# A new order for the hypergraph operator, a new end, and the first adjacency in two transfers

**Trace summary.** The page is one execution under the profiler, slowest core; times in us unless marked ns, Lnnn a source line. Parts: engine busy times, 40 slices in busy tenths (PEclk is TensorE's granted clock), DMA queues, the critical chain, the costliest instruction groups (busy, mean ns, idle before and its releaser), DMA issues.

```text
span 230.9 us, 3905 instructions; the slowest of 8 cores (229.2 to 230.9 us)
## 1 busy us (share of the span) xinstructions
PE 219.4 (95%) x1067; PEld 184.9 (80%) x1067; DVE 174.5 (76%) x395; ACT 111.6 (48%) x185; POOL 23.9 (10%) x42
## 2 busy tenths in 40 slices
PE   4999999999999999999999999999999999999960
PEld 3988888888888888888888888888888888888840
DVE  4276999897999689948757699948667688856881
ACT  2356979621425796812134796712125797302140
POOL 1000000000111230001022130001022230010221
PEclk9999999999999999999999999999999999999996
DMA  6999314100000008300400003000000012000017
GB/s 121 289 299 215 128 47 135 50 1 0 3 0 0 1 33 230 151 0 13 173 0 0 3 38 146 0 0 3 0 0 1 4 64 118 0 3 1 1 49 133
DMA packets 6213, 14.15 MB, mean 61 GB/s; under 512 B 560, under 2 KB 560, under 8 KB 5808
## 3 DMA queue, kind: packets, MB, share of 16 engines
q1 hardware_dynamic: 6192, 13.91, 20.8%
HBM read 9.71 MB, written 4.19 MB: 60 GB/s over the span
## 4 chain that ended last, share of the span: by engine, by line
PE 87%; DVE 4%; issue 2%; DMA 1%; ACT 1%; POOL 1%; DVEq 0%; POOLq 0%; ACTq 0%
PE p_main L383 12%; PE p_main L387 12%; PE p_main L382 12%; PE p_main L515 8%; PE p_main L517 8%; PE p_main L516 8%; PE p_at L374 6%; PE p_main L421 3%; PE p_stat L515 2%; PE p_stat L517 2%; PE p_stat L516 2%; DMA adjt_sb<-adjt 1%; DVE resid L907 1%; PE p_agg L477 1%; PE p_agg L475 1%
## 5 line engine op out<-in xcount | busy, mean ns | idle before, releaser
L382 PE MATMUL p_main<-ath,w1h 128*128 128x512 f32 x120 | 47.0, 391 | 0.0
L383 PE MATMUL p_main<-ath,w1l 128*128 128x512 f32 x120 | 46.7, 389 | 0.0
L387 PE MATMUL p_main<-atl,w1h 128*128 128x512 f32 x120 | 46.7, 389 | 0.0
L515 PE MATMUL p_main<-w2h,rh 128*128 128x512 f32 x96 | 38.6, 402 | 0.0
L517 PE MATMUL p_main<-w2h,rl 128*128 128x512 f32 x96 | 37.5, 390 | 0.0
L516 PE MATMUL p_main<-w2l,rh 128*128 128x512 f32 x96 | 37.4, 390 | 0.0
L988 DVE TENSOR_TENSOR rl<-rr,rh 128x512 fp32r<-128x512 f32 x32 | 22.0, 689 | 9.3 <-ACT rr L620 9.3
L688 ACT ACTIVATE yh<-centred,small 128x512 fp32r<-128x512 f32 x15 | 10.8, 720 | 33.5 <-POOL small L1105 17.9
L615 ACT ACTIVATE rh<-p_main,vectors_sb 128x512 fp32r<-128x512 f32 x32 | 21.8, 682 | 10.3 <-PE p_main L387 10.3
L387 PEld LDWEIGHTS p_main<-atl,w1h 128*128 128x128 f32 x120 | 22.5, 188 | 4.7
L383 PEld LDWEIGHTS p_main<-ath,w1l 128*128 128x128 f32 x120 | 22.5, 188 | 4.6
(11 more groups left out here) (158 smaller groups left out, 354.3 us busy)
## 6 DMA issues: line engine op xcount, KB each, us to landing
x_sb<-x SPq DMA_DIRECT2D x3, 1024.0 KB, 6.8
out<-t_sb SPq DMA_DIRECT2D x3, 1024.0 KB, 4.1
adjt_sb<-adjt SPq DMA_DIRECT2D x4, 256.0 KB, 3.2
x_sb<-x SPq DMA_DIRECT2D x4, 256.0 KB, 6.5
x_sb<-w2t SPq DMA_DIRECT2D x1, 1024.0 KB, 11.0
resid<-w1t SPq DMA_DIRECT2D x2, 512.0 KB, 11.9
t_sb<-w2t SPq DMA_DIRECT2D x1, 1024.0 KB, 9.3
out<-t_sb SPq DMA_DIRECT2D x4, 256.0 KB, 3.9
```

Of the source, the lines that this page charges most:

```text
L382: pe.matmul(p_main[ht % MAIN][:], w1h[:, dt, cols], ath[:, dt], start=dt == 0, stop=False)
L383: pe.matmul(p_main[ht % MAIN][:], w1l[:, dt, cols], ath[:, dt], start=False, stop=False)
L387: last = pe.matmul(p_main[ht % MAIN][:], w1h[:, dt, cols], atl[:, dt], start=False, stop=dt == DT - 1)
L515: pe.matmul(acc, rh[:, ht, rows], w2h[:, ht, piece.cols], start=ht == 0, stop=False)
```

**Old kernel.**

| what | before |
|---|---|
| time, median of 3 runs | 232.38 us (232.37 to 232.79) |
| the profiled execution's own time | 232.45 us |
| span of its slowest core (core 1) | 230.9 us (the eight: 229.2 to 230.9) |
| TensorE busy | 219.4 us, 95% |
| VectorE busy | 174.5 us, 76% |
| ScalarE busy | 111.6 us, 48% |
| GpSimd busy | 23.9 us, 10% |
| TensorE busy from 22 to 205 us | 183.0 of 183 us |
| TensorE busy from 0 to 12 us | 8.7 of 12 us |
| TensorE busy from 222 us on | 1.0 of 9 us |

**Task.**

```python
H = (adj != 0)                       # [128 graphs, 128 nodes, 128 edges]
w = adj[:, 0, :]                     # edge weights: first row of the adjacency
def hypergraph_conv(x, W, b):
    Dn = 1 / (H @ w)                 # per node, 0 where the sum is 0
    Be = 1 / H.sum(axis=1)           # per edge
    return Dn * (H @ (Be * (H.T @ (x @ W.T)))) + b
h = layer_norm(relu(hypergraph_conv(x, W1, b1)), gamma, beta)   # 512 -> 1024
y = hypergraph_conv(h, W2, b2) + x                              # 1024 -> 512
out = (t - mean(t)) / sqrt(var(t) + 1e-5)   where t = x + y     # over 512 features
```

**Change tried.** For batch 0 the products for the columns and rows of D are gone. The operator is scaled by 1/D on VectorE and transposed on TensorE, as in the other batches, and ScalarE copies it to `gt`. The first adjacency comes as two transfers of two graphs each, and VectorE starts on the first. Ten products with ones instead of four are put ahead on TensorE. In every batch the node sums and counts are read in another order. At the end the aggregation of the last graph's first half stands behind tile 5 instead of tile 3, VectorE's order is new, EPS is added within the statistics instead of behind them, and the last normalisation and store go in halves, the second store from ScalarE.

```diff
-            load_adj(0)
+            sp.dma_start(adjt_sb[:, halves[0]], adjt[0, :, halves[0]]).then_inc(adj_first_loaded, 16)
...
+            act.dma_start(adjt_sb[:, halves[1]], adjt[0, :, halves[1]]).then_inc(adj_loaded, 16)
             act.wait_ge(ones_ready, 1)
             act.activation(ones_r[:], ones[:], ACT.Copy).then_inc(ones_r_ready, 1)
             scale_edges(0)
-            copy_d_rows()
+            copy_gt(0)
...
-            keep_warm(4)
-            first_d_columns()
-            first_operator()
+            keep_warm(10)
+            operator(0)
             keep_warm(2)
+            pe.wait_ge(ident_ready, 1)
+            transpose_operator(0)
+            keep_warm(0)
             first_hidden()
...
+            def first_edge_scales():
...
+                dve.wait_ge(adj_first_loaded, 16)
+                dve.tensor_copy(beht_w[:, halves[0], P], adjt_sb[:, halves[0], 0]).then_inc(w_ready, 1)
+                compared(0)
+                compared(1)
+                dve.wait_ge(adj_loaded, 16)
+                dve.tensor_copy(beht_w[:, halves[1], P], adjt_sb[:, halves[1], 0]).then_inc(w_ready, 1)
+                compared(2)
+                guarded(0)
+                compared(3)
+                inverted(0)
+                guarded(1)
+                dve.wait_ge(be_steps, 2)
+                edges_scaled(0).then_inc(beht_graph_ready, 1)
+                inverted(1)
+                edges_scaled(1).then_inc(beht_first_ready, 1)
...
+                denominators(0)
+                inverse(0)
+                dve.wait_ge(d_steps, 4)
+                scaled(0)
+                denominators(1)
+                scaled(1).then_inc(g_first_ready, 1)
+                inverse(1)
+                dve.wait_ge(d_steps, 8)
+                scaled(2)
+                scaled(3).then_inc(g_last_ready, 1)
...
-        LATE_ADD = 5
+        LATE_ADD, LAST_HALF_AT = 5, 5
...
                     second, third, half, end = of_batch[1:]
+                    piece_statistics(second)
                     normalised_half(half)
-                    piece_statistics(second)
+                    graph_statistics(second)
+                    graph_variance(b, second.g)
                     add_residual(b, third)
-                    graph_statistics(second)
                     piece_statistics(third)
-                    graph_variance(b, second.g)
                     add_residual(b, half)
                     graph_statistics(third)
                     normalised_half(end)
                     graph_variance(b, third.g)
                     piece_statistics(half)
+                    guard_variance(half)
                     add_residual(b, end)
                     piece_statistics(end)
+                    dve.wait_ge(guarded, 1)
                     graph_statistics(end)
-                    graph_variance(b, end.g)
                     dve.wait_ge(rstd2_ready, GB * NB)
-                    dve.tensor_scalar(t_sb[:, end.g], t_sb[:, end.g], mean_var2[:, end.g, 0:1],
-                                      rstd2[:, end.g:end.g + 1], ALU.subtract, ALU.mult).then_inc(end_ready, 1)
+                    for piece in (half, end):
+                        dve.tensor_scalar(t_sb[:, end.g, piece.cols], t_sb[:, end.g, piece.cols],
+                                          mean_var2[:, end.g, 0:1], rstd2[:, end.g:end.g + 1],
+                                          ALU.subtract, ALU.mult).then_inc(end_ready, 1)
...
+            act.wait_ge(end_ready, 2)
+            act.dma_start(out[NB - 1, :, GB - 1, DI // 2:], t_sb[:, GB - 1, DI // 2:]).then_inc(stored, 16)
```

More of the change, by code:

```diff
@@ L111, in adj_resnorm_kernel @@
         beht_w = sb("beht_w", [P, GB, P + 2])
-        small = sb("small", [P, 14, GB])
+        small = sb("small", [P, 16, GB])
         g_sums = sb("g_sums", [P, 2, GB])
@@ L130, in adj_resnorm_kernel @@
         gt_halves = prep4[:, :HALF], stat4[:, :HALF]
-        d_columns = p_main[0][:, :GB]
-        d_rows = p_main[1][:].rearrange("p (g c) -> p g c", g=GB)
         p_fold = p_prep[:, :2 * GB * BLOCKS]
@@ L138, in adj_resnorm_kernel @@
         negmean1, msq1, var1, rstd1, shift1, vare2, rstd2, bias2 = (small[:, i] for i in range(6, 14))
+        dinv, counts = (small[:, i] for i in range(14, 16))
         t_flat, resid_flat = (t[:].rearrange("p g d -> p (g d)") for t in (t_sb, resid))
@@ L156, in adj_resnorm_kernel @@
         w1_first_loaded = [sem(f"w1_first_loaded{i}") for i in range(2)]
-        adj_loaded = sem("adj_loaded")
+        adj_loaded, adj_first_loaded = sem("adj_loaded"), sem("adj_first_loaded")
         stored = sem("stored")
@@ L171, in adj_resnorm_kernel @@
         s_done, gt_done, at_done = (sem(n) for n in ("s_done", "gt_done", "at_done"))
-        d_columns_done, d_rows_done, drec_ready, d_rows_ready = (
-            sem(n) for n in ("d_columns_done", "d_rows_done", "drec_ready", "d_rows_ready"))
         z_done, y_done, stats_done, agg_done = (
@@ L178, in adj_resnorm_kernel @@
             sem(n) for n in ("beht_last_ready", "gt_ready", "gth_ready", "ath_ready", "norm_ready"))
+        beht_graph_ready = sem("beht_graph_ready")
         rh_ready, r_ready, q_ready, yh_ready = (sem(n) for n in ("rh_ready", "r_ready", "q_ready", "yh_ready"))
@@ L189, in adj_resnorm_kernel @@
             sem(n) for n in ("centred_ready", "shift_steps", "ys_ready", "yl_ready", "resid_full", "t_ready"))
-        bns_ready, mean_var2_ready, vare2_ready, end_ready = (
-            sem(n) for n in ("bns_ready", "mean_var2_ready", "vare2_ready", "end_ready"))
+        bns_ready, mean_var2_ready, vare2_ready, guarded, end_ready = (
+            sem(n) for n in ("bns_ready", "mean_var2_ready", "vare2_ready", "guarded", "end_ready"))
         gtl_ready, sumsq_steps, rstd1_ready, rstd2_ready, bias2_ready = (
@@ L198, in adj_resnorm_kernel @@
         T_AT, FOLD_AT, BETA_AT, Y_AT, EARLY_BETA = (0, 5), (1, 3), (2, 2), ((2, 5), (3, 3)), 3
-        LATE_ADD = 5
-        FIRST_D_STEPS = 4
-        BE_STEPS, D_STEPS, VAR1_STEPS, SUM_STEPS = 2, 9, 6, HT - 1
+        LATE_ADD, LAST_HALF_AT = 5, 5
+        BE_STEPS, DREC_STEPS, D_STEPS, VAR1_STEPS, SUM_STEPS = 2, 9, 10, 6, HT - 1
         def summed(b, ht):
@@ L234, in load_adj @@
             def load_adj(b):
[L236 to L240, removed]
+                sp.wait_ge(ht_ready, GB * b)
+                sp.wait_ge(w_ready, b + 1)
                 sp.dma_start(adjt_sb[:], adjt[b]).then_inc(adj_loaded, 16)
@@ L296, in _ @@
                     sp.wait_ge(norm_ready, GB * (NB - 1) + g + 1)
+                    sp.dma_start(out[NB - 1, :, g], t_sb[:, g]).then_inc(stored, 16)
                 else:
                     sp.wait_ge(end_ready, 1)
-                sp.dma_start(out[NB - 1, :, g], t_sb[:, g]).then_inc(stored, 16)
-            sp.wait_ge(stored, 16 * (NB - 1 + GB))
+                    sp.dma_start(out[NB - 1, :, g, :DI // 2], t_sb[:, g, :DI // 2]).then_inc(stored, 16)
+            sp.wait_ge(stored, 16 * (NB + GB))
         @block.tensor
@@ L313, in operator @@
                     pe.wait_ge(ones_column_ready, 1)
-                pe.wait_ge(w_ready, b + 1)
+                pe.wait_ge(w_ready, b + 1 if b == 0 else b + 2)
                 if b > 1:
@@ L319, in operator @@
                 for half, ready in enumerate((beht_first_ready, beht_last_ready)):
-                    pe.wait_ge(ready, b + 1)
+                    if b == 0 and half == 1:
+                        pe.wait_ge(w_ready, 2)
+                    if b > 0 or half == 1:
+                        pe.wait_ge(ready, b + 1)
                     for i in range(HALF):
                         g = half * HALF + i
+                        if b == 0 and half == 0:
+                            pe.wait_ge((beht_graph_ready, ready)[i], 1)
                         last = pe.matmul(s_and_d[half][:, i], ht_sb[:, g], beht_w[:, g], start=True, stop=True)
                     last.then_inc(s_done, 1)
[L326 to L353, removed]
             def transpose_operator(b):
                 for half, ready in enumerate((g_first_ready, g_last_ready)):
-                    pe.wait_ge(ready, b)
+                    pe.wait_ge(ready, b + 1)
                     for g in range(HALF):
@@ L496, in between_terms @@
                     aggregate_y(b, of_batch[GB - 2])
-                if i == GB and ht == 3:
+                if i == GB and ht == LAST_HALF_AT:
                     aggregate_y(b, of_batch[GB - 1])
@@ L555, in scale_edges @@
             def scale_edges(b):
-                act.wait_ge(be_steps, BE_STEPS * (b + 1))
+                act.wait_ge(be_steps, BE_STEPS * (b + 1) + 2)
                 act.wait_ge(ht_ready, GB * (b + 1))
@@ L564, in scale_edges @@
                 last.then_inc(beht_last_ready, 1)
-            def copy_d_rows():
-                act.wait_ge(d_rows_done, 1)
-                act.activation(g_sb[:], d_rows, ACT.Copy).then_inc(d_rows_ready, 1)
             def scale_last_graphs(b):
```

(94 more changed lines are left out.)

**Effect.** The kernel now needs 0.85% less time.

The changed kernel takes 230.63 us (median of 4 runs, 230.16 to 230.78) where the kernel before took 232.50 us beside it: a ratio of 0.9915, 95% interval 0.9896 to 0.9933, so 1.9 us less. Run again later beside the last experiment it took 230.97 us against 232.40 us: 0.9948 (0.9930 to 0.9965). The change is faster in both sets; its size is 1.4 to 1.9 us.

A forecast was written before the change was run, and what follows sets the result against it. TensorE is never idle from 22 to 205 us, so only start and end can gain: 1.6 us before the x products plus 0.3 us at the end, 1.9 us in sum, gives 230.5 us, range 229.2 to 231.6 us.

The forecast's parts named there:

- The rate: Start of batch 0, TensorE: ten products with ones bring passes of 128 columns to the faster rate, about 0.4 us gained.
- The new operator order: Start of batch 0: takes out 1.94, 0.8 and 0.5 us; adds VectorE steps, two transposes and a copy, about 2.05 us.
- the products that spread 1/D: Start of batch 0, on the chain to the operator: their removal takes out 1.94 us.
- working graph by graph: Start of batch 0: working on half the adjacency brings the operator products another 0.5 us forward.
- VectorE's work between product and transpose: Start of batch 0: VectorE's added inverse and scaling cost about 1.1 us.
- ScalarE's copy: Start of batch 0: the added copy by ScalarE costs about 0.45 us.
- the end: Tail behind the last useful product: EPS, half stores and VectorE's new order together give 0.3 us.
- EPS within the statistics: Tail: adding EPS there takes out the step from 225.22 to 225.52 us, 0.3 us.
- half stores: Tail, last store: halving it should save about 0.3 us.
- VectorE's order: Tail: the new order puts two dependent steps ahead of the last half's normalisation, costing 0.3 us.
- What follows in batch 0 moves along: Batch 0 behind the start: later work shifts with the 1.6 us less before the x products.
- The strongest way to end slower: Ten slow products hold TensorE until 6.6 us, second adjacency half late, VectorE's order delays end: about 232.9 us; slower, chance 0.05.

The follow-up runs named there:

- the last experiment: Changed kernel with VectorE's old order of the last pieces and the first half's aggregation behind tile 3 again: 230.27 us, ratio 0.9918 to the kernel before.

**Why the time came out as predicted, and which steps did not.**

The forecast was 230.5 us and faster; the time was 230.63 us, and 230.97 us when run again, both within the range of 229.2 to 231.6 us. That the gain lies at the start held. Its parts did not all hold, and the total was met because errors of opposite sign met in it: that it came so close is in part luck.

**The main cause is the start of batch 0, and most of it is TensorE's rate there.** On the mean of the eight cores the first hidden product (the first product with W1) comes at 11.6 to 11.8 us instead of 13.5 us. With only the number of products with ones raised from four to ten in the old kernel, that product came at 12.04 us and the time fell from 232.32 to 231.37 us; with only that number put back to four in the changed kernel, the time rose from 230.97 to 231.91 us, nearly back to the old one (232.40 and 232.32 us beside them). So the rate is most of the lead at the first hidden product, and half to two thirds of the gain in time. In the old kernel TensorE stood still from 3.52 us to the first product for D at 5.37 us on its slowest core, and its passes of 128 columns still took 0.24 us at 8 to 10 us. Its timeline there:

```profile
1.47 2.05 PE L308 MATMUL p_agg<-ones 128*128 128x128 f32 x8 [1.47 <-DVE ones L956]
5.37 1.84 PE L330 MATMUL p_main<-adjt_sb,ht_sb 128*128 128x1 f32 x8 [1.85 <-DVE ht_sb L703]
```

Ten products with ones leave it hardly a gap, and the operator's passes run at about 0.15 to 0.18 us, the transposes at 0.2 us an instruction. On one core of the changed kernel's first profile and two of its second the first four passes still take 0.25 to 0.28 us; these cores have the latest first hidden products of their profiles.

**The rate was under-sized.** It was priced at about 0.4 us; putting four products back cost 0.71 to 0.95 us at the first hidden product and 0.94 us in the time, and in the old kernel ten products were worth 1.49 us there and 0.95 us in the time.

**The new operator order was over-sized, in part because its removed products were priced at the slow rate.** The forecast took out 1.94 us for the products that spread 1/D, 0.8 us for the sums D and 0.5 us for working graph by graph, put in about 2.05 us, and added the rate on top. At the slow rate that was fair: the changed kernel with four products has its first hidden product 1.0 us earlier than the old kernel (13.53 to 12.53 us). But with ten products in both, the new order's lead is 0.1 to 0.5 us (12.04 us against 11.58 to 11.97 us in four profiles with the new start), since the spreading takes 1.14 us and the product for D 0.80 us then. The two savings overlap: 1.49 us by the rate alone, 1.0 us by the order alone, 1.6 to 1.95 us by both. The steps put in were mis-sized too: VectorE's work between product and transpose, counted at 1.1 us, holds the chain of the slowest core for 2.41 us (6.75 to 9.16 us), as the last two graphs have to be scaled before the second transposes; ScalarE's copy, counted at 0.45 us, is not on that chain.

In the time the rest of the change is worth more than this lead. With ten products and the old end in both (the aggregation's place, VectorE's order, EPS and the store as before), the new start took 230.57 us and the old one 231.37 us: 0.80 us less, with intervals that lie apart. The two profiles show 0.1 us of it at the first hidden product and 0.3 us between the last projection and the last normalisation (11.25 us instead of 11.56 us); where the remainder comes from stays open.

**The two transfers of 128 KB are not what brings the operator forward.** The forecast gave 0.5 us to working graph by graph on half the adjacency. The operator products did start 1.1 to 1.3 us earlier in all, as counted (1.3 us), but with the adjacency in one transfer they start at 5.92 us, against 5.66 to 5.89 us with two and 6.93 us in the old kernel. The first hidden product moved by nothing that the profiles can show; in the time, 231.24 us against 230.97 us is not clear of the intervals. One reason is that the ten products with ones hold TensorE: when the changed kernel was run again the operand was ready 0.26 us earlier than with one transfer, but on four of eight cores the product waited 0.15 to 0.6 us for TensorE, and 0.10 us of the lead was left.

**The step that failed outright is the end.** It was to give 0.3 us: 0.3 by EPS, 0.3 by half stores, less 0.3 for VectorE's order. EPS within the statistics saved 0.26 us, as counted: with it, and the old order, the last normalisation starts 10.99 us behind the start of the last projection, without it 11.25 us. The order of VectorE with the later aggregation cost 0.60 us, twice the count: 11.59 us instead of 10.99 us, and 230.97 us instead of 230.27 us (intervals that just overlap). The half stores saved nothing that shows: from the last normalisation to the span's end the mean of eight cores is 3.66 to 4.48 us in the five profiles with them and 3.87 to 4.16 us in the three without, with single cores from 3.2 to 5.5 us. Together the new end is 0.34 us slower up to the last normalisation than the old end in the same kernel, and the old end with the new start took 230.57 us. The Trainium skill, in DMA: Bandwidth & Descriptors, section "Issuing engines are not separate DMA queues", says that transfers started by different engines interleave on the same 16 DMA engines and that this saves only the time of issuing. The trace agrees: no gain shows from a store on a second queue, and the two halves of the adjacency land 2.6 and 2.8 us from issue on the slowest core of the changed kernel run again, 0.1 to 0.2 us apart on every core.

**"What follows in batch 0 moves along" held on most cores, not on all.** In the old kernel every core needs 7.8 us from its first hidden product to the third hidden tile and 193.1 us from there to the last projection, and none waits for a weight. In the changed kernel some of the earlier cores run into W1 and W2: one core of the first profile loses 1.2 us to the second part of W1 (ScalarE waits 2.1 us), another 1.1 us to the first half of W2 (1.5 us), and a core of the second profile 1.4 us. Two more cores of the second profile lose 0.7 us each with no such wait: their granted clock falls to 0.81 and 0.82 between 24 and 28 us, after TensorE had been busy without a break from 16 us on, and its products of 512 columns start 0.26 us apart instead of 0.23 us. Core 2 (us, busy time and instructions of PE, PEld, DVE, ACT, POOL, then PEclk, DMA share, GB/s):

```profile
20.00:24.00 4.00, 4.00 (x19) 3.32 (x18) 4.00 (x6) 3.82 (x8) 0.00 (x0) 0.96 0.92 230
24.00:28.00 4.00, 4.00 (x16) 3.31 (x16) 4.00 (x7) 3.91 (x7) 0.00 (x0) 0.81 0.21 79
```

On the mean of eight cores the losses are 0.3 us in each profile. Which cores they take changes from run to run.

The strongest way to end slower, that the ten products run slowly and hold TensorE until 6.6 us, came about in part. They sped up along the way, later on some cores than on others, and end at 5.3 to 6.1 us; on about half of the cores they hold the operator up, by at most 0.6 us, and the operator products start at 5.4 to 6.1 us.

Open stays why the old end takes 11.53 us in the old kernel and 11.25 us in the changed one. The difference begins with the first `yh` of the last batch, which ScalarE starts 0.48 us behind GpSimd's power in one and 0.21 us behind in the other; no run takes that apart.

**What to carry to other kernels.**

Before a chain of products is shortened, see at which rate they run: compare the passes of one shape along the timeline, and try filling the gap ahead of them first, which here was one number and worth half to two thirds of the gain. How long the filler should be was not tried; ten products held up the operator on some cores. Removed work is to be priced at the rate that the changed kernel will have, or the same time is saved twice on paper. In a tail that one engine carries, keep an independent operation between a result and its reader, and change one thing of it at a time, for here a good step hid behind a bad one.

**What the runs showed of the hardware.**

A short burst of products with ones that was followed by a gap was lost here. With 2.05 us of them from 1.47 us and a gap of 2.3 us, the operator's passes behind it took 0.26 to 0.30 us; with the burst drawn out to the first operator product they took 0.15 to 0.18 us on most cores. No run separates the gap from the length of the burst; on the slowest core of the changed kernel's first profile 0.5 us stood between the two, and the passes took 0.18 us all the same. The Trainium skill, in TensorE: Matmul & The Clock Gate, section "What's actually happening", says that the clock passes 1.2 GHz when idle and 2.4 GHz when busy. The trace agrees with two levels: passes of 128 columns at 0.24 us in the spreading of 1/D and at 0.12 us in the x products. The granted clock in the table by stretch reads 1.00 all the while, so in these first 12 us only the length of the passes shows the level. Kernel with four products, core 2, and changed kernel, core 5 (us, busy time and instructions of PE, PEld, DVE, ACT, POOL, then PEclk, DMA share, GB/s):

```profile
4.00:12.00 8.00, 5.91 (x27) 5.21 (x28) 4.81 (x31) 2.02 (x6) 0.00 (x0) 1.00 0.94 251
```

```profile
4.00:12.00 8.00, 6.25 (x43) 5.25 (x43) 5.16 (x32) 2.58 (x6) 0.00 (x0) 1.00 0.99 272
```

In the same 8 us and at nearly the same busy time TensorE gets through 27 instructions in the one and 43 in the other.

VectorE's dependent neighbours cost more than expected: 0.79 us from the start of an add of 128x512 to the statistics that read it, 0.60 us to an operation that does not, with the add 0.68 us long in both.
